# Depthwise convolution with a softmax gate: three matmuls a channel over 64, 128 and 128 columns instead of two over 192, five band slots instead of six, and a new order of each engine

### What does this kernel compute?

```python
v = group_norm(x, groups=32)                       # each group: 4 channels x 32 x 32
x3, x5, x7 = dwconv(v, w3, b3, pad=1), dwconv(v, w5, b5, pad=2), dwconv(v, w7, b7, pad=3)
x_out = einsum('bchw,oc->bohw', concat([x3, x5, x7], axis=1), w_pw) + b_pw
g = mean(x_out, axis=(2, 3))
h = mish(g @ w_a1.T + b_a1)
weights = softmax(h @ w_a2.T + b_a2, axis=1)       # (32, 3)
out = x + einsum('bk,bkchw->bchw', weights, stack([x3, x5, x7], axis=1))
```

### Which lines change?

Three things are changed together.

- The convolution of a channel is three matmuls instead of two: the 3x3 branch (64 columns) from one slab in the middle, and the 5x5 and 7x7 branches (128 columns each) from the same two slabs as before. The band matrix has 5 slots a channel instead of 6, so a matmul record moves 64, 128 and 128 columns, 320 in all instead of 384.
- Rows of the own channels are laid out on the host so that normalising reads and writes in one contiguous run.
- The order of every engine is new: row tile 1 is loaded ahead of the first bands, whose zeroing is split between VectorE and GpSimd; transposes of groups 1 and 2 come earlier, those of group 3 later; the gate's stages come earlier; ScalarE takes the bias and the first branch of the evicted units channel by channel, VectorE adds the others to x and then the ScalarE part, and GpSimd adds only the bias of units 4 to 9.

Left out of the diff below are the renumbered waits, the reads of columns in the new layout and the old code of what was replaced on the host.

```diff
-BAND_SLOTS = [(-3, 0), (-3, 1), (-3, 2), (1, 0), (1, 1), (1, 2)]
-ROLE = NK * PAIR
-NS = 2 * ROLE
+BAND_SLOTS = [(-1, 0), (-3, 1), (-3, 2), (1, 1), (1, 2)]
+
+ROLES = ((1, slice(0, 1), slice(0, 2)), (0, slice(1, 3), slice(2, 6)), (2, slice(1, 3), slice(6, 10)))
+NS = PAIR * len(BAND_SLOTS)
...
-ACT_ROWS = (4, 5)
+ACT_ROWS = (4,)
...
             load_rows(0)
             sp.dma_start(packs["pack_b"][:, :], t["pack_b"][:, :]).then_inc(pack_b_in, 16)
+            load_rows(1)
             load_bands(0)
-            load_rows(1)
             load_rows(2)
             load_rows(3)
             load_bands(1)
             load_rows(4)
             load_rows(5)
+            load_bands(2)
             load_rows(6)
             load_rows(7)
-            load_bands(2)
             sp.dma_start(packs["pack_g"][:, :], t["pack_g"][:, :]).then_inc(gate_in, 16)
             load_bands(3)
...
+            for u in range(EVICTED_UNITS):
+                sp.wait_ge(x_added, u + 1)
+                store(sp, u)
             for u in range(EVICTED_UNITS, len(UNITS)):
-                sp.wait_ge(mixed, u + 1)
+                sp.wait_ge(mixed, u - EVICTED_UNITS + 1)
                 store(sp, u)
...
@@ -456,7 +467,12 @@
 
                 first, n = UNITS[u]
                 act.wait_ge(evicted, first + n)
-                nc.scalar.activation(mix[:, first:first + n, :], branch(u, 0), ACT.Copy, scale=wt[:, 0:1]).then_inc(weighed, 1)
+                act.wait_ge(bias_mixed, BMIX)
+                for c in range(2 * first, 2 * (first + n)):
+                    at = c % 2 * SPX
+                    last = nc.scalar.activation(mix[:, c // 2, at:at + SPX], y_own[:, c // 2, at:at + SPX], ACT.Identity,
+                                                bias=bmix[:, c:c + 1], scale=wt[:, 0:1])
+                last.then_inc(weighed, 1)
 
...
             evict(0)
             corners(0)
             evict(1)
+            place(1, 0)
             evict(2)
-            place(1, 0)
+            place(1, 2)
             evict(3)
-            place(1, 2)
+            place(1, 4)
             evict(4)
-            place(1, 4)
+            row_sums(0)
+            row_means()
             evict(5)
-            row_sums(0)
-            evict(6)
-            row_sums(1)
-            row_means()
-            evict(7)
             row_squares(0)
-            evict(8)
-            row_squares(1)
             row_variances()
             place(2, 0)
+            evict(6)
+            place(2, 2)
+            evict(7)
+            place(2, 4)
+            evict(8)
+            corners(1)
             evict(9)
-            corners(1)
-            place(2, 2)
-            place(2, 4)
             evict(10)
-            place(3, 0)
-            evict(11)
-            place(3, 2)
-            place(3, 4)
             act.wait_ge(hid_weights, 1)
             nc.scalar.activation(w_hid[:, :], ps[:, GATE_BANK, 160:160 + NK * NH], ACT.Copy).then_inc(hid_copied, 1)
             nc.scalar.activation(b_hid[:, :], ps[0:NH, GATE_BANK, 140:141], ACT.Identity,
                                  bias=b_a1[:, 0:1]).then_inc(hid_copied, 1)
-            evict(12)
-            evict(13)
+            evict(11)
             act.wait_ge(gate_dve, GATE_CLAMPED)
             nc.scalar.activation(gate[:, 2, :], gate[:, 1, :], ACT.Exp).then_inc(gate_act, 1)
-            evict(14)
+            evict(12)
+            place(3, 0)
+            evict(13)
             act.wait_ge(gate_dve, GATE_MAX)
             nc.scalar.activation(sm[:, 0:3], ps[:, GATE_BANK, 128:131], ACT.Exp, bias=sm[:, 4:5],
                                  accum_out=sm[:, 5:6]).then_inc(gate_act, 1)
+            place(3, 1)
+            place(3, 2)
+            evict(14)
+            place(3, 3)
+            place(3, 4)
             evict(15)
             act.wait_ge(gate_dve, GATE_WEIGHTS)
             for u in range(EVICTED_UNITS):
                 weigh(u)
-            for u in range(EVICTED_UNITS):
-                act.wait_ge(x_added, u + 1)
-                store(nc.scalar, u)
...
         def _(pool):
             nc.gpsimd.memset(ones[:, :], 1.0).then_inc(ones_set, 1)
+            nc.gpsimd.memset(bands[:, 0, W // 2:W, :].rearrange("p w x -> p (w x)"), 0.0).then_inc(bands_zeroed[0], 1)
             nc.gpsimd.memset(minus_half[:, :], -0.5).then_inc(minus_half_set, 1)
...
@@ -596,32 +610,22 @@
                 nc.gpsimd.tensor_tensor(x, x, bmix[:, 2 * first:2 * (first + n)].unsqueeze(2).broadcast_to((P, 2 * n, SPX)),
                                         ALU.add).then_inc(biased, 1)
 
-            def add_mix(u):
-
-                first, n = UNITS[u]
-                pool.wait_ge(biased, u + 1)
-                pool.wait_ge(mixed, u + 1)
-                x = x_own[:, first:first + n, :]
-                nc.gpsimd.tensor_tensor(x, x, mix[:, first:first + n, :], ALU.add).then_inc(x_added, 1)
-
             scales(0)
             strip_halves(0, slice(0, 2))
             scales(1)
             strip_halves(0, slice(2, 4))
             strip_tree(0, NJ)
             middle(0)
+            scales(2)
             products(0)
-            scales(2)
             strip_halves(1, slice(0, 2))
             strip_halves(1, slice(2, 3))
             strip_tree(1, DVE_STRIPPED.start)
             middle(1)
             products(1)
             scales(3)
-            for u in range(len(UNITS)):
+            for u in range(EVICTED_UNITS, len(UNITS)):
                 add_bias(u)
-                if 0 < u <= EVICTED_UNITS:
-                    add_mix(u - 1)
 
...
                 dve.wait_ge(neg_mean_ready[set_of(r)], 1)
                 dve.wait_ge(scale_ready[set_of(r)], 1)
                 for top, bottom in halves:
-                    to = xn[:, r, PAD * W + top * W:PAD * W + bottom * W]
-                    nc.vector.tensor_scalar(to.rearrange("p (h w o) -> p h o w", o=OCT, w=OCT_W),
-                                            pixels[:, r, top:bottom, :].rearrange("p h (o w) -> p h o w", w=OCT_W),
+                    nc.vector.tensor_scalar(xn[:, r, (PAD + top) * W:(PAD + bottom) * W], rows[:, r, top * W:bottom * W],
                                             neg_mean[:, r:r + 1], scale[:, r:r + 1], ALU.add, ALU.mult).then_inc(normed, 1)
...
-            nc.vector.memset(bands[:, 0, :, :].rearrange("p w x -> p (w x)"), 0.0).then_inc(bands_zeroed[0], 1)
+            nc.vector.memset(bands[:, 0, 0:W // 2, :].rearrange("p w x -> p (w x)"), 0.0).then_inc(bands_zeroed[0], 1)
...
             deviations(1)
+            row_stats(2, (0,))
             variances(1)
-            row_stats(2)
+            row_stats(2, (1,))
             normalise(1)
             row_stats(3, (0,))
             place(1, 1)
             row_stats(3, (1,))
-            place(1, 3)
             aggregate(2)
             deviations(2)
-            row_stats(6)
+            place(1, 3)
             variances(2)
+            row_stats(5)
+            normalise(2)
             product_sums(0)
-            normalise(2)
-            normalise(3)
+            row_stats(6, (0,))
             place(2, 1)
-            place(2, 3)
+            row_stats(6, (1,))
             row_stats(7)
             aggregate(3)
-            place(3, 1)
-            place(3, 3)
+            place(2, 3)
             row_strips(1, DVE_STRIPPED)
             column_strips(1, DVE_STRIPPED)
             deviations(3)
+            normalise(3)
             variances(3)
...
                 first, n = UNITS[u]
-                own = (mix if u < EVICTED_UNITS else x_own)[:, first:first + n, :]
+                own = x_own[:, first:first + n, :]
                 return nc.vector.scalar_tensor_tensor(own, branch(u, k), wt[:, k:k + 1], own, ALU.mult, ALU.add)
 
             def add_and_go_on(u, k):
@@ -819,13 +821,22 @@
             for u, (first, n) in enumerate(UNITS):
                 if u < EVICTED_UNITS:
                     dve.wait_ge(evicted, first + n)
-                    dve.wait_ge(weighed, u + 1)
+                    dve.wait_ge(x_in[0], 16)
                 else:
-                    dve.wait_ge(biased, u + 1)
+                    dve.wait_ge(biased, u - EVICTED_UNITS + 1)
                     dve.wait_ge(conv_done, first + n)
                     add_and_go_on(u, 0)
                 add_and_go_on(u, 1)
-                add_branch(u, 2).then_inc(mixed, 1)
+                last = add_branch(u, 2)
+                if u < EVICTED_UNITS:
+                    own = x_own[:, first:first + n, :]
+                    added[0] += 1
+                    last.then_inc(branch_added, 1)
+                    dve.wait_ge(branch_added, added[0])
+                    dve.wait_ge(weighed, u + 1)
+                    nc.vector.tensor_tensor(own, own, mix[:, first:first + n, :], ALU.add).then_inc(x_added, 1)
+                else:
+                    last.then_inc(mixed, 1)
...
@@ -916,55 +927,54 @@
             def between(pair, n):
 
                 at = (pair, n)
```

(115 more changed lines are left out.)

### What did one profiled run look like?

How to read it: one execution, slowest core, us unless ns; L and a number is a source line. 1 busy time by engine, 2 the same in 40 slices (tenths; PEclk the granted TensorE clock), 3 DMA queues, 4 the chain that set the end, 5 groups by cost and what they waited for, 6 DMA issues and landing times.

```text
span 95.0 us, 1284 instructions; the slowest of 8 cores (92.5 to 95.0 us)
## 1 busy us (share of the span) xinstructions
PE 73.9 (78%) x432; PEld 69.2 (73%) x432; DVE 52.6 (55%) x102; ACT 29.2 (31%) x63; POOL 39.6 (42%) x61
## 2 busy tenths in 40 slices
PE   5998688989997729596619999999992009999960
PEld 5996678979975638495519997899990009999950
DVE  3932655765598504502486101579999698004891
ACT  5960471544379561604311122294000000000000
POOL 7802033598439980000054000029999998000000
PEclk9999999999999996559995559999999975589998
DMA  1978899999999987000063000081384214200131
GB/s 42 265 160 148 297 303 306 301 314 307 297 324 355 292 180 290 38 0 0 0 175 95 0 0 0 0 215 51 86 235 158 108 66 158 110 0 0 55 110 55
DMA packets 4998, 14.00 MB, mean 147 GB/s; under 512 B 896, under 2 KB 1536, under 8 KB 4736
## 3 DMA queue, kind: packets, MB, share of 16 engines
q1 hardware_dynamic: 4272, 12.75, 46.2%
q10 hardware_dynamic: 720, 1.18, 3.4%
HBM read 11.83 MB, written 2.10 MB: 147 GB/s over the span
## 4 chain that ended last, share of the span: by engine, by line
PE 44%; DVE 21%; POOL 11%; DMA 7%; issue 7%; ACT 4%; SPq 2%; POOLq 0%; DVEq 0%; ACTq 0%
PE ps L1006 31%; PE ps L886 9%; DMA rows<-x_rows_dram 7%; DVE x_own L811 6%; POOL x_own L605 5%; POOL x_own L596 5%; DVE bn L634 3%; DVE bands L700 3%; DVE xn L669 3%; SPq L361 2%; DVE dev L655 2%; ACT xT L335 2%; DVE xT L335 1%; ACT junk L436 1%; PE ps L896 1%
## 5 line engine op out<-in xcount | busy, mean ns | idle before, releaser
L1006 PE MATMUL ps<-bands,xT 128*128 128x192 f32 x256 | 53.3, 361 | 7.6 <-DVE x_own L811 6.7
L1006 PEld LDWEIGHTS ps<-bands,xT 128*128 128x128 f32 x256 | 47.2, 213 | 8.1 <-issue 7.0
L886 PE MATMUL ps<-pack_a_sb,xn 128*128 128x128 f32 x72 | 12.3, 306 | 5.9 <-ACT xT L335 4.0
L596 POOL TENSOR_TENSOR x_own<-x_own,bmix 128x512 f32<-128x512 f32 (+2 forms) x10 | 10.7, 1088 | 11.9 <-DVE bmix L800 11.9
L886 PEld LDWEIGHTS ps<-pack_a_sb,xn 128*128 128x128 f32 x72 | 9.6, 157 | 8.1 <-issue 6.2
L811 DVE SCALAR_TENSOR_TENSOR x_own<-ps,wt,x_own 128x512 f32<-128x512 f32 (+2 forms) x18 | 10.1, 572 | 7.9 <-PE ps L1006 6.5
L453 ACT COPY y_own<-ps 128x384 f32<-128x384 f32 x16 | 7.6, 475 | 19.5 <-PE ps L1006 19.5
L335 DVE COPY xT<-ps 128x512 f32<-128x512 f32 x8 | 5.5, 690 | 14.4 <-PE ps L886 14.4
L811 DVE SCALAR_TENSOR_TENSOR mix<-y_own,wt,mix 128x512 f32<-128x512 f32 x8 | 11.4, 1457 | 0.1
L634 DVE BATCH_NORM_STATS2 bn<-rows 128x6 f32<-128x512 f32 x12 | 7.9, 681 | 1.1 <-DMA rows<-x_rows_dram 1.1
L335 ACT COPY xT<-ps 128x512 f32<-128x512 f32 (+1 forms) x12 | 6.2, 513 | 7.0 <-PE ps L886 6.9
(11 more groups left out here) (75 smaller groups left out, 51.9 us busy)
## 6 DMA issues: line engine op xcount, KB each, us to landing
rows<-x_rows_dram SPq DMA_DIRECT2D x7, 512.0 KB, 9.7
bands<-bands_dram SPq DMA_DIRECT2D x16, 168.0 KB, 3.5
bands<-bands_dram SPq DMA_DIRECT2D x16, 132.0 KB, 4.4
x_own<-x_tiles_dram SPq DMA_DIRECT2D x2, 1024.0 KB, 8.1
out_dram<-x_own ACTq DMA_DIRECT2D x4, 256.0 KB, 2.1
out_dram<-x_own SPq DMA_DIRECT2D x3, 256.0 KB, 2.0
rows<-x_rows_dram SPq DMA_DIRECT2D x2, 256.0 KB, 3.3
pack_g_sb<-pack_g_dram SPq DMA_DIRECT2D x1, 333.5 KB, 11.4
```

The lines of the kernel that those rows point to most:

```text
L596: nc.gpsimd.tensor_tensor(x, x, bmix[:, 2 * first:2 * (first + n)].unsqueeze(2).broadcast_to((P, 2 * n, SPX)), ALU.add).then_inc(biased, 1)
L886: last = nc.tensor.matmul(ps[:, bank, n * P:(n + 1) * P], xn[:, group, at:at + WIN], ident[:, :], start=True, stop=True, is_transpose=True)
L1006: ins = nc.tensor.matmul(out[:, half, :, :, :], xT[:, c, 2 * BC * role:2 * BC * role + P], rhs, start=(role == 0), stop=(role == 1))
```

### How fast was the old version?

| | before |
|---|---|
| time, median of 3 runs | 96.18 us (96.0 to 96.53) |
| profiled execution, its own time | 96.79 us |
| its span on the slowest core (0) | 95.0 us; others 92.5 to 94.5 |
| mean granted clock of core 0 | 0.888 |
| TensorE (PE) matmuls | 73.9 us busy, 78% of the span, 432 records |
| convolution (L1006) | 256 records of 128x192, 53.3 us busy |
| transposes (L886) | 72 records of 128x128, 12.3 us busy |
| VectorE, ScalarE, GpSimd busy | 52.6, 29.2, 39.6 us |
| TensorE idle, and on what | 6.7 us on DVE `x_own` L811 (once); 4.0 on ACT `xT` L335; 3.4 on DVE `spread` L657; 1.9 on DVE `xn` L669 |
| chain that ended last, by engine | PE 44%, DVE 21%, POOL 11%, DMA 7%, issue 7% |
| DMA | 14.0 MB; near saturation from about 10 to 37 us, at some 300 GB/s |
| last convolution ends | 89.2 us (78.46 + 10.73 of the chain) |

### What was expected?

The prediction took the gate to bound the kernel's last third. 96.2 minus 4 (order), 4 (earlier data, waits), 2 (mixing) and 1.5 (matmuls) gave 84.7 us, range 80 to 90.5.

### Faster or slower?

Run time went down by 12.1%.

| | before | after |
|---|---|---|
| time, median | 96.09 us (95.24 to 96.53, four runs) | 85.55 us (84.26 to 87.27, four runs) |
| ratio after to before | | 0.8787, 95% interval 0.864 to 0.8934 |
| profiled execution, and its span | 96.79 us, 95.0 us | 84.42 us, 82.6 us |
| spans of the cores | 92.5 to 95.0 us | 78.0 to 82.6 us |
| softmax weights written | 62.53 us | 49.06 us |

The kernel is 12% faster. Some executions of either kernel run some per cent longer at a lower granted clock; the medians are over all executions and the ratios over the others alone, so a difference of two kernels can differ by 1 to 2 us between the two readings, and both are given where it matters.

The account below looks back on a forecast made before the run.

Parts of the forecast that it names:

- the 8 us for order and earlier data: Ahead of the softmax weights: 4 us from the new order, 4 us from earlier data and fewer waits.
- the 3.5 us for mixing and for smaller matmuls: Two terms of the sum: 2 us from mixing the evicted units, 1.5 us from the convolution's matmuls.
- the gate bounds the last third: Last third: weights at 62.5 us, VectorE's additions 11.57 us, TensorE waiting 6.71 us for PSUM until about 78.4 us.
- less TensorE work ahead of the weights gives 4 us, and fewer waits 3 to 6 us more: Before the weights: means, logits two pairs earlier, group 4's transposes mostly behind, 4 us; fewer waits maybe 3 to 6 us.
- statistics come 2 to 3 us earlier because row tile 1 no longer waits for the zeroing: At loading: row tile 1 skips the 2.63 us band zeroing, band bytes fall a sixth; statistics 2 to 3 us earlier.
- the smaller matmuls save 1 to 2 us: Convolution: 320 instead of 384 columns a channel, 64-column records costing about their weight load, saves 1 to 2 us.
- the price of a record with few columns: Convolution at half clock: 187 ns for 32 columns with full weight load; a 64-column record costs about its weight load.
- the 213 ns that the forecast gave to 128 columns: Convolution at half clock: a 128-column record takes some 213 ns, beside 320 ns for 192 columns.
- mixing gets 2 us cheaper and TensorE's stall mostly vanishes: After the weights: VectorE's twelve operations take 10 to 12 us beside less GpSimd work; stall mostly gone, 2 us saved.
- Eight pairs of 1.3 us behind the stall, then a tail of 6 us: Kernel's end before the change: after TensorE's PSUM wait, eight pairs at 1.3 us each, then 6 us.
- The slower outcome: Earlier gate stages catch TensorE before data, waits halve its clock, 64 extra matmuls cost more: about 97.5 us; slower 0.04.

### Why was the prediction right in direction and size, and where its steps failed?

The forecast was 84.7 us (80 to 90.5); the kernel takes 85.55 us. The direction and the bound (the gate) were right. That the sum came out within 1 us is in part luck: the 8 us for order and earlier data were far too little, since in the profiled executions the weights came 13.5 us earlier, and the 3.5 us for mixing and for smaller matmuls did not come at all, mixing being 1 us dearer.

**The main cause.** The last group statistics stood behind other work of the same in-order queues, and the gate's matmuls behind them. Before, the spread came 10.6 us after the last aggregate; with group 3's normalising, transposes and copies moved behind the statistics, and TensorE's sum for them from pair 11 to 9, it comes 3.5 us after it, and the softmax weights come at 49.06 us instead of 62.53. With group 3 and the gate put back in their old order, all else new, the kernel took 95.02 us instead of 85.55: 9.5 of the 10.5 us gained. With only the gate's matmuls put two pairs later it took 87.47 us (ratios 0.9202 and 0.8787), so some 2 to 4 us are the place of the gate and 6.6 to 7.5 us that of group 3 and its statistics. Which queue counts for how much is read from the traces and not from a run: of the 7.1 us between aggregate and spread, 4.6 are TensorE's coming late to the sum, behind 14 transposes and ten convolution records, and 2.2 are VectorE's, where two copies stood that waited 3.71 and 2.81 us for TensorE.

**That the gate bounds the last third: right.** From the end of TensorE's stall to the end it takes 16.5 us before and 16.6 after, and everything gained arrived through earlier weights.

**That less TensorE work ahead of the weights gives 4 us, and fewer waits 3 to 6 us more (in the sum, 4 and 4): right in kind, too small.** The forecast counted TensorE's work that moves behind the gate; it missed what stood between the last aggregate and the spread, 7.1 of the 13.5 us. In the kernel before, that was readable: TensorE idled 2.85 us for `spread` at 49.58 us, and ahead of it VectorE idled 3.71 and 2.81 us for transposes. GpSimd's product of the last features waited 8.5 us for the same queue. The price includes TensorE's clock: after such a wait, with the old order put back, the granted clock was 0.56 and a record took 207 ns instead of 112.5 (24 records, 4.96 us).

**That statistics come 2 to 3 us earlier because row tile 1 no longer waits for the zeroing: the size came true for the last statistics, the reason did not.** The last aggregate is at 35.92 us against 38.95, 3 us earlier. But on the slowest cores the two sets before it are no earlier (16.76 against 15.29 us, 24.99 against 24.60). On every core the 3 us and more arise between the third set and the last: 10.9 us pass there after, 14.0 to 15.5 before. The trace shows what stood there: the last row statistics (37.64 us) came behind a copy of group 2's slab that had waited 4.22 us for TensorE (37.03), and that copy now stands behind the aggregate. No run has this move alone. Nor does the convolution start earlier: the cores begin it between 14.0 and 17.9 us, before between 14.1 and 15.7. On four of the eight the 18 first transposes take 3.7 to 4.1 us instead of 2.16 (before, on one, 3.58). The three that began last, at 17.0 to 17.9 us, have spans of 81.0 to 82.6 us and the two that began at 14.0 have 78.0, but one that began at 14.4 has 81.3. Warm-up matmuls in one run of 18 changed neither the starts nor, within the noise, the time (85.53 us). What slows TensorE on some cores there is not settled.

**That the smaller matmuls save 1 to 2 us: wrong.** At full clock a channel takes 0.675 us in six records (112.5 ns each on average) with 320 columns; with 384 columns it took 0.65 us in four. The convolution became 25 ns a channel longer, 1.6 us over 64 channels at most, not shorter. The old order with the three matmuls took 96.37 us beside 96.45 us without them, and the new order with two matmuls 85.34 us against 85.55 us: nothing measurable either way. After the stall, too, the last eight pairs take 13.42 us as 96 records and took 13.32 us as 64. The step that failed is the price of a record with few columns: 187 ns for 32 columns, at half clock, is an average of six records in which the second starts 73 ns after the first. The other four steps are 213 to 214 ns each (starts at 51.09, 51.16, 51.37, 51.59, 51.80 and 52.01 us), which is just the 213 ns that the forecast gave to 128 columns. So a record of 64 columns saves nothing against one of 128, and six at 213 ns are 1.28 us, as four at 320 are. At full clock, too, it was readable: four transposes of 128 columns took 0.44 us in the chain before, 110 ns each, so that six records are no less than the 0.65 us of four with 192.

```profile
21.34 0.44 PE ps L886 x4
```

The Trainium skill, "TensorE: Matmul & The Clock Gate", section "LDWEIGHTS (loading the stationary operand)", says that a weight load takes its number of columns divided by 1.2, in ns: 107 ns for 128 columns. By that rule a stream in which every record has a full weight load takes at least 107 ns a record, however few columns it moves; at full clock the 112.5 ns here agree within 6 ns. At a granted clock of 0.50 the trace has 213 ns, twice that, and there the measurement decides.

**That mixing gets 2 us cheaper and TensorE's stall mostly vanishes: wrong.** From the weights to the end of the stall it takes 16.95 us, before 15.93. The forecast looked at VectorE and GpSimd alone, and for these it held: VectorE's twelve operations on the evicted pairs take 9.4 us without their waits, where the eight before took 11.57. But they spread over 13.6 us. ScalarE now does the first branch in 32 activations of 128x64 (435 ns each, 10.72 us in all), where four of 128x512 took 2.56 us, and it starts 2.9 us after the weights because copies of group 3's slabs stand ahead. VectorE waits 4.2 us for it in four places, TensorE 3.69 us, and its granted clock is 0.50 in the 5 us that follow. With four whole activations, the bias left out, the kernel took 81.29 us instead of 85.55 (ratios 0.8471 and 0.8787): this step costs 3.0 to 4.3 us against what was possible, though part of that is work left out.

The Trainium skill, "ScalarE: Activation LUTs", section "What ACT_TABLE_LOAD costs", gives an activation 186 ns, 0.833 ns per element, about 93 ns more for each per-partition operand, and 93 ns of overlap between neighbours. As an estimate from that page, 64 elements with two such operands are 425 ns, 332 ns apart, and 512 elements with one are 706 ns. The trace agrees: 435 ns, 335 ns apart (10.72 us by 32), and 707 ns before.

**Eight pairs of 1.3 us behind the stall, then a tail of 6 us: misread.** In the kernel before, the chain leaves TensorE at pair 29, not 31: 89.2 us is the end of that pair, and the last convolution ends at 91.8 us. From the end of the stall, 10.7 us pass until pair 29 is done, six pairs, since the granted clock is 0.51 in the first 5.6 us. This didn't touch the sum, as the stage is alike in both kernels.

**The slower outcome** (97.5 us, by earlier stages that meet TensorE too early) didn't happen: TensorE waits for the means 0.31 us, for normalised rows 1.7 us, and for the last spread not at all.

Two parts of the change have no run of their own: the rows laid out for contiguous normalising, where one operation on 1024 pixels takes 0.81 us instead of 1.26, and the new order of groups 1 and 2. With group 3 and the gate put back they leave 1.1 us of the gain by the medians (ratio 0.9886, 0.977 to 1.0001), which is hardly clear of noise.

### What carries over to other kernels?

Between the last data and a value on which the end hangs, read every in-order queue that the value passes, on each engine: what was placed ahead of it there costs its whole length, waits for a third engine included. Here the last statistics took 10.6 us to pass two queues and 3.5 us when less stood in them, though VectorE was busy for only 55% of the span.

Before splitting a matmul to move fewer columns, look at the spacing of single records with a full weight load and few columns, and leave out the first step of a stretch, which can be short. Below that spacing (here 112 ns at full clock) columns are free and a further matmul is not.

When work is moved to an idle engine, count instructions times fixed cost on it, and what stands ahead of it in its queue: 32 small activations cost 10.7 us where four large ones cost 2.6.

### What did the hardware show that was not expected?

- In a stream of records with full weight loads, 64 moving columns are as dear as 128: a channel's two records of 64 and four of 128 columns take 112.5 ns each on average at full clock, and in the stretch at granted clock 0.50 there are 23 records in 5.0 us, 217 ns each. At both levels the six take about as long as four of 192.
- The pace at the start differs between cores of one execution: the same 18 transposes took 2.16 us on core 0 and 4.07 us on core 5, although the granted clock shows 1.00 for both stretches; on core 1, with 3.82 us, it shows 0.55. The spacing of records is the safer reading there.
- A stall of 3.69 us was followed by 5 us at a granted clock of 0.50, and a stall of 1.5 us by 11 us at 1.00.
